# The transposed loads of the next token tile are issued one tile earlier

## The chip, the cores and the metric

The kernel runs on all eight cores of one Trainium2 chip. Each core computes one sequence of the batch on its own, with all the weights; nothing is exchanged between cores. The metric is device time in microseconds of the slowest core.

## The reference

One transformer layer for X of shape (8, 4096, 1024), float32: attention with one head, then eight experts (two chosen per token) and a shared one, each of the two halves followed by a layernorm.

```python
Q = X @ W_q + b_q;  K = X @ W_k + b_k;  V = X @ W_v + b_v        # 1024 x 1024 each
A = softmax(einsum('bsd,btd->bst', Q, K) / sqrt(1024), axis=2)
x = layernorm(X + einsum('bst,btv->bsv', A, V))

# experts: D = 1024, H = 1408, E = 8, top 2
scores = softmax(x @ gate_w.T);  idx = top_k(scores + gate_b, 2)
rw = scores at idx, 0 elsewhere
y = sum_e rw[:, e] * (silu((x @ w1[e] + b1[e]) * (x @ w3[e] + b3[e])) @ w2[e] + b2[e])
z = silu((x @ sw1 + sb1) * (x @ sw3 + sb3)) @ sw2 + sb2
out = layernorm(x + y + z)
```

## The kernel before

It has three stages, each behind a barrier of all engines. Stage 1 makes K, V and Q of the 4096 tokens. Stage 2 does attention and the first layernorm for 32 blocks of 128 tokens, and writes the result twice to device memory, as float32 (x2_scr) and as bf16 (x2b_scr). Stage 3, which the change touches, does the experts, and starts at about 2133 us.

Stage 3 works on four tiles of TT = 1024 tokens (`for tt in range(ntile)`, line 734). For each tile:

- SP issues eight transposing loads (lines 737 to 741). Each brings 1024 tokens by 128 features of x2b_scr, transposed, into `x2fm[xslot]`, with `xslot = tt % 2`; x2fm has two buffers. As all eight write the one buffer, each waits on SP for the one before.
- SP then issues the load of the float32 rows into y_sb (line 742). y_sb is one buffer, so this waits for the output stores of the tile before. In the profile its source is named x_scr.
- Gating (lines 750 to 815), for eight groups of 128 tokens (j): eight small matmuls of x2fm with the gate weights into one of two p3o banks (L759), a copy to SBUF (L762), an exp on ScalarE (L768), and then a chain of small DVE instructions that finds the two largest scores (L787 to L814). DVE and PE work through the groups in order, PE at most two groups ahead.
- Nine experts (line 817): for 11 blocks of hidden features and two halves of the tile, eight matmuls with w1 (L836) and eight with w3 (L844) into the four p3h banks, on DVE L850 and L856, on ScalarE the silu (L860). After the first expert the term of b2 is added to y_sb (L888). Then the matmuls with w2 (L900) and the sum into y_sb (L907; L913 for the shared expert).
- Eight layernorms of y_sb in place (the lines of `_emit_layernorm`, 187 to 232; L230 is its last instruction), each followed by a store of 128 rows to out on SP (line 925).

A single dispatcher records every instruction in program order and puts it at the end of its engine's list. `Buf` objects hold the last writer and the readers of a buffer, and from them come the waits (`_deps`, `_resolve`). Each engine works through its list in order. So does SP: a load whose wait isn't met holds everything behind it. All SP loads and stores are recorded at lines 53 to 60, which is where the profile shows them: L56 is a transposing load, L60 any other. The weights are loaded from POOL (`load_w13`, `load_w2e`): w1 and w3 of the next expert at the start of each expert, into two pairs of buffers, w2 behind each expert, into a single one.

Of the kernel before, what the change touches and what calls it, by code (L numbers as in the profile page):

```python
# [234 lines left out]
def build_core_program(cfg):  # L235
# [5 lines left out]
    TT = cfg["TT"]  # L241
# [4 lines left out]
    ndc = D // 128  # L246
# [4 lines left out]
    ntile = S // TT  # L251
# [32 lines left out]
    x2b_scr = nc.dram_tensor("x2b_scr", [S, D], BF16, kind="Internal").ap()  # L284
# [16 lines left out]
    ch_xf = [Chan(prog, "sync", f"ch_xf{i}") for i in range(2)]  # L301
# [12 lines left out]
    b_x2bscr = [Buf(f"x2b_scr{t}") for t in range(ntile)]  # L314
# [58 lines left out]
    for dc in range(ndc):  # L373
# [5 lines left out]
                reads=[b_gw, b_idf], writes=[b_pf[bank]])  # L379
# [3 lines left out]
                reads=[b_pf[bank]], writes=[b_gwt])  # L383
# [3 lines left out]
            reads=[b_ones, b_gb], writes=[b_pf[0]])  # L387
    prog.op("vector", lambda E_: E_.tensor_copy(gbrep[:], pf[0][0:128, 0:E]),
            reads=[b_pf[0]], writes=[b_gbrep])

    for (stage, bstage, dest, bdest) in ((b1stage, b_b1s, b1c, b_b1c),
                                         (b3stage, b_b3s, b3c, b_b3c)):
        for hc in range(nhc):
# [5 lines left out]
                    reads=[bstage, b_idf], writes=[b_pf[bank]])  # L399
# [4 lines left out]
                    reads=[b_pf[bank]], writes=[bdest])  # L404

    for (bsrc, dest, bdest) in ((bq_sb, bqc, b_bqc), (bk_sb, bkc, b_bkc)):
        for kc in range(nkc):
# [5 lines left out]
                    reads=[b_bqkv, b_idf], writes=[b_pf[bank]])  # L413
# [3 lines left out]
                    reads=[b_pf[bank]], writes=[bdest])  # L417
    prog.op("vector",
            lambda E_: E_.tensor_scalar(bqc[:], bqc[:], float(scale), None, OP.mult),
            reads=[b_bqc], writes=[b_bqc])  # L420

    for (c0, cl) in splits(DK, 512):
# [4 lines left out]
                reads=[b_ones, b_bqkv], writes=[b_pf[bank]])  # L427
# [3 lines left out]
                reads=[b_pf[bank]], writes=[b_bvrep])  # L431
# [16 lines left out]
    for (w_d_, w_sb_, b_w_) in ((wk_d, wk_sb, b_wk), (wv_d, wv_sb, b_wv),  # L448
# [3 lines left out]
                    writes=[b_w_])  # L452
# [10 lines left out]
    for blk in range(ntb):  # L463
# [3 lines left out]
                   writes=[b_xblk])  # L467
        for dc in range(ndc):
            bank = dc % 2
            for tc in range(4):  # L470
# [4 lines left out]
                        reads=[b_xblk, b_idb], writes=[b_bf16b[bank]])  # L475
# [3 lines left out]
                    reads=[b_bf16b[bank]], writes=[b_xfm])  # L479

        for kc in range(nkc):
            bank = kc % 3
            for dc in range(ndc):
# [6 lines left out]
                        reads=[b_wk, b_xfm], writes=[b_f32b[bank]])  # L490
# [4 lines left out]
                    reads=[b_f32b[bank], b_bkc], writes=[b_ksb])  # L495

        for tc in range(4):
            for (v0, vl) in splits(DK, 512):
                bank = (tc * 2 + v0 // 512) % 3
                for dc in range(ndc):  # L500
# [6 lines left out]
                            reads=[b_wv, b_xfm], writes=[b_f32b[bank]])  # L507
# [5 lines left out]
                        reads=[b_f32b[bank], b_bvrep], writes=[b_vsb])  # L513

        for kc in range(nkc):
            bank = kc % 3
            slot = kc % 2
            for dc in range(ndc):
# [6 lines left out]
                        reads=[b_wq, b_xfm], writes=[b_f32b[bank]])  # L525
# [4 lines left out]
                    reads=[b_f32b[bank], b_bqc], writes=[b_qstage[slot]])  # L530
            ch_qs[slot].dma(q_scr[kc, :, t0:t0 + 512], qstage[slot][:],
                            reads=[b_qstage[slot]], writes=[b_qscr])
# [142 lines left out]
    x2fm = [sb(f"x2fm{i}", [128, ndc * TT], BF16, p3) for i in range(2)]  # L675
# [17 lines left out]
    b_x2fm = [Buf(f"x2fm{i}") for i in range(2)]  # L693
# [35 lines left out]
    def load_w2e(e, tt):  # L729
        ch_w2[(e + tt) % 2].dma(w2_sb[:].rearrange("p (c d) -> p c d", c=nhc),  # L730
                                w2_d[e].rearrange("(c p) d -> p c d", p=128),
                                writes=[b_w2])

    for tt in range(ntile):
        tb0 = tt * TT
        xslot = tt % 2
        for dc in range(ndc):
            ch_xf[xslot].dma(x2fm[xslot][:, dc * TT:(dc + 1) * TT],
                             x2b_scr[tb0:tb0 + TT, dc * 128:(dc + 1) * 128],
                             reads=[b_x2bscr[tt]], writes=[b_x2fm[xslot]],  # L740
                             transpose=True)
        ch_y.dma(y_sb[:].rearrange("p (j d) -> p j d", j=nj),
                 x2_scr[tb0:tb0 + TT, :].rearrange("(j p) d -> p j d", p=128),
                 reads=[b_x2scr[tt]], writes=[b_ysb])
# [5 lines left out]
        for j in range(nj):  # L750
            gb_ = ops_[j % 2]
            b_gb_ = b_ops[j % 2]
            for dc in range(ndc):
                prog.op("tensor",
                        lambda E_, o=gb_[:, 0:E],
                        l=x2fm[xslot][:, dc * TT + j * 128: dc * TT + (j + 1) * 128],
                        r=gwt[:, dc * E:(dc + 1) * E],
                        st=(dc == 0), sp=(dc == ndc - 1):
                        E_.matmul(o, l, r, start=st, stop=sp),  # L759
                        reads=[b_x2fm[xslot], b_gwt], writes=[b_gb_])  # L760
            prog.op("vector", lambda E_, i=gb_[:, 0:E], br=b_gb_:
                    E_.tensor_copy(lg[:], i),  # L762
                    reads=[b_gb_], writes=[b_lg])
            prog.op("vector",
                    lambda E_: E_.reduce_max(gstat[:, 0:1], lg[:], AX, negate=True),
                    reads=[b_lg], writes=[b_gstat])
            prog.op("scalar",
                    lambda E_: E_.activation(eg[:], lg[:], AF.Exp,  # L768
                                             bias=gstat[:, 0:1], scale=1.0),
                    reads=[b_lg, b_gstat], writes=[b_eg])  # L770
            prog.op("vector",
                    lambda E_: E_.reduce_sum(gstat[:, 1:2], eg[:], AX),
                    reads=[b_eg], writes=[b_gstat])
            prog.op("vector", lambda E_: E_.reciprocal(gstat[:, 2:3], gstat[:, 1:2]),
                    reads=[b_gstat], writes=[b_gstat])
            sc_ap = rw_all[:, j * E:(j + 1) * E]
            prog.op("vector",
                    lambda E_, o=sc_ap: E_.tensor_scalar(o, eg[:], gstat[:, 2:3],
                                                         None, OP.mult),
                    reads=[b_eg, b_gstat], writes=[b_rw])  # L780
            prog.op("vector",
                    lambda E_, o=sc_ap: E_.tensor_tensor(biased[:], o, gbrep[:],
                                                         OP.add),
                    reads=[b_rw, b_gbrep], writes=[b_biased])
            for e in range(E):
                prog.op("vector",
                        lambda E_, e=e: E_.tensor_scalar(gtmp[:], biased[:],  # L787
                                                         biased[:, e:e + 1],
                                                         None, OP.is_gt),
                        reads=[b_biased], writes=[b_gtmp])  # L790
                prog.op("vector",
                        lambda E_, e=e: E_.reduce_sum(rankb[:, e:e + 1], gtmp[:], AX),
                        reads=[b_gtmp], writes=[b_rankb])
            for e in range(1, E):
                prog.op("vector",
                        lambda E_, e=e: E_.tensor_scalar(gtmp[:, 0:e],
                                                         biased[:, 0:e],
                                                         biased[:, e:e + 1],
                                                         None, OP.is_equal),
                        reads=[b_biased], writes=[b_gtmp])  # L800
                prog.op("vector",
                        lambda E_, e=e: E_.reduce_sum(gstat[:, 3:4], gtmp[:, 0:e], AX),
                        reads=[b_gtmp], writes=[b_gstat])
                prog.op("vector",
                        lambda E_, e=e: E_.tensor_tensor(rankb[:, e:e + 1],
                                                         rankb[:, e:e + 1],
                                                         gstat[:, 3:4], OP.add),
                        reads=[b_gstat, b_rankb], writes=[b_rankb])
            prog.op("vector",
                    lambda E_: E_.tensor_scalar(gtmp[:], rankb[:], float(TOPK),  # L810
                                                None, OP.is_lt),
                    reads=[b_rankb], writes=[b_gtmp])
            prog.op("vector",
                    lambda E_, o=sc_ap: E_.tensor_tensor(o, o, gtmp[:], OP.mult),  # L814
                    reads=[b_gtmp, b_rw], writes=[b_rw])

        for e in range(EE):
            wsel, bsel = w13_sb[wslot(e, tt)], b_w13[wslot(e, tt)]
# [5 lines left out]
            for hc in range(nhc):  # L824
                for cc in range(ncol):
# [4 lines left out]
                    for dc in range(ndc):  # L830
# [6 lines left out]
                                reads=[bsel[0], b_x2fm[xslot]], writes=[bp1])  # L837
                    for dc in range(ndc):
# [6 lines left out]
                                reads=[bsel[1], b_x2fm[xslot]], writes=[bp3])  # L845
# [5 lines left out]
                            reads=[bp1, b_b1c], writes=[b_t1r[tsl]])  # L851
# [5 lines left out]
                            reads=[bp3, b_b3c, b_t1r[tsl]], writes=[b_t1r[tsl]])  # L857
# [3 lines left out]
                            reads=[b_t1r[tsl]], writes=[b_hsb])  # L861

            if e == 0:
                for j in range(nj):
# [3 lines left out]
                            reads=[b_rw], writes=[b_rwp])  # L868
# [3 lines left out]
                            reads=[b_rwp, b_rwp_one, b_idb], writes=[b_rtp])  # L872
                prog.op("vector",
                        lambda E_: E_.tensor_copy(rwt[0:EE, 0:TT], rtp[0:EE, 0:TT]),
                        reads=[b_rtp], writes=[b_rwt])
                for j in range(nj):
                    for (v0, vl) in splits(D, 512):
# [6 lines left out]
                                reads=[b_rwt, b_b2all], writes=[b_ops[ob]])  # L884
# [4 lines left out]
                                reads=[b_ops[ob], b_ysb], writes=[b_ysb])  # L889

            for j in range(nj):
                for (v0, vl) in splits(D, 512):
                    ob = (j * ((D + 511) // 512) + v0 // 512) % 2
                    for hc in range(nhc):
# [6 lines left out]
                                reads=[b_hsb, b_w2], writes=[b_ops[ob]])  # L901
                    if e < E:
# [5 lines left out]
                                reads=[b_ops[ob], b_rw, b_ysb], writes=[b_ysb])  # L908
                    else:
# [4 lines left out]
                                reads=[b_ops[ob], b_ysb], writes=[b_ysb])  # L914
# [58 lines left out]
```

How the kernel before makes its waits and increments, by code:

```python
    def _resolve(self, eng, deps):  # L98
        wm = self.wm[eng]
        own = ("e", eng)
        for t in deps:
            if t.key == own and eng == "tensor":
                continue
            if wm.get(t.key, 0) >= t.val:
                continue
            wm[t.key] = t.val
            t.needed = True
            self.cmds[eng].append(
                lambda E, t=t: E.wait_ge(t.sem, t.ival))
# [36 lines left out]
    def finalize(self, end_toks):  # L146
        for t in end_toks:
            self.cmds["sync"].append(
                lambda E, s=t.sem, v=t.val: E.wait_ge(s, v))
        for e, toks in self.toks.items():
            n = 0
            for t in toks:
                if t.needed:
                    n += 1
                t.ival = n
        with self.nc.Block() as block:
            @block.tensor
            def _(eng):
                for f in self.cmds["tensor"]:
                    f(eng)
            @block.vector
            def _(eng):
                for f in self.cmds["vector"]:
                    f(eng)
            @block.scalar
            def _(eng):
                for f in self.cmds["scalar"]:
                    f(eng)
            @block.sync
            def _(eng):
                for f in self.cmds["sync"]:
                    f(eng)
            @block.gpsimd
            def _(eng):
                for f in self.cmds["gpsimd"]:
                    f(eng)
```

## Time and profile before

| | us |
|---|---|
| median of the three runs shown | 7255.3 |
| the three runs | 7216.2, 7255.3, 7674.0 |
| the profiled execution: device time | 7253.9 |
| its span on the slowest core, core 7 | 7252.4 |
| spans of the other cores | 7201.2 to 7237.8 |
| mean granted TensorE clock of the cores | 0.887 to 0.892 |

PE is the matmul engine, PEld its weight loads, DVE VectorE, ACT ScalarE, POOL GpSimd, SP the queue of SyncE. Times in a timeline are microseconds from the start of the span. L56 is line 56 of the kernel. "[idle before <-releaser]" is how long the engine had been idle and what ended it. The granted clock is in parts of the full 2.4 GHz; 0.50 is the lower level of 1.2 GHz.

### The profile page before, as it was taken

To read this page: it belongs to the slowest core of one execution; us is meant where nothing else is said; L and a number is where in the kernel's file an instruction comes from. 1 tells how busy PE (TensorE), PEld (TensorE's weight loads), DVE (VectorE), ACT (ScalarE), POOL (GpSimd) and SP (SyncE) were. 2 spreads that over 40 slices of the span, in tenths; PEclk is the share of its full clock that TensorE was granted. 3 is DMA by queue.
4 is the path that set the end of the run, shared out by engine and by line. 5 is a ranking of instruction groups with operands and counts; after the bars stand their busy time and mean duration, and the time that the engine had idled before them with its cause. 6 is when DMAs were issued, how large, how long until landed. Compare 5 with 4: busy or idle time off the path is not lost.

```text
span 7252.4 us, 73802 instructions; the slowest of 8 cores (7201.2 to 7252.4 us)
## 1 busy us (share of the span) xinstructions
PE 5719.5 (79%) x26324; PEld 2559.0 (35%) x26324; DVE 2992.7 (41%) x5512; ACT 748.4 (10%) x1121; POOL 128.4 (2%) x156
## 2 busy tenths in 40 slices
PE   5997676676651999997199999729999962999996
PEld 2433232232320444443044444304444431444442
DVE  2335444444433434333443333344333334433334
ACT  0001101101100111111011111101111110111111
POOL 0000000000000000000000000000000000000000
PEclk9788888888875999998599999859999986999998
DMA  3110101111033235445223443522444351244531
GB/s 63 38 38 27 35 27 35 28 34 35 27 63 78 48 58 87 69 75 87 67 48 65 80 78 67 97 57 48 68 77 82 63 102 53 48 73 72 88 57 40
DMA packets 233110, 431.79 MB, mean 60 GB/s; under 512 B 72327, under 2 KB 80648, under 8 KB 232750
## 3 DMA queue, kind: packets, MB, share of 16 engines
q0 software_dynamic: 138128, 334.52, 27.6%
q1 hardware_dynamic: 94622, 92.54, 4.1%
q8 instruction: 217, 3.56, 0.2%
q14 instruction: 143, 1.17, 0.1%
HBM read 694.44 MB, written 50.33 MB: 103 GB/s over the span
## 4 chain that ended last, share of the span: by engine, by line
PE 77%; DVE 10%; DMA 7%; issue 4%; ACT 1%; DVEq 1%; SPq 0%; ACTq 0%; POOL 0%; POOLq 0%
PE p3o L900 19%; PE p3h L836 19%; PE p3h L844 19%; PE p2s L589 7%; PE p2o L641 7%; DMA x2fm<-x2b_scr 3%; PE p1f L489 2%; DMA qblk<-q_scr 2%; DMA out<-y_sb 2%; PE p1f L506 2%; PE p1f L524 2%; DVE at_sb L624 1%; DVE gtmp L787 1%; DVEq L109 1%; DMA xblk<-x 1%
## 5 line engine op out<-in xcount | busy, mean ns | idle before, releaser
L836 PE MATMUL p3h<-x2fm,w 128*128 128x512 bf16 x6336 | 1509.4, 381 | 113.7 <-DVE t1r L850 113.7
L844 PE MATMUL p3h<-x2fm,w 128*128 128x512 bf16 x6336 | 1500.6, 380 | 0.0
L900 PE MATMUL p3o<-w_sb,h_sb 128*128 128x512 bf16 x6336 | 1383.8, 381 | 64.8 <-ACT h_sb L860 63.9
L836 PEld LDWEIGHTS p3h<-x2fm,w 128*128 128x128 bf16 x6336 | 622.0, 98 | 868.8 <-issue 128.9
L900 PEld LDWEIGHTS p3o<-w_sb,h_sb 128*128 128x128 bf16 x6336 | 619.7, 98 | 828.9 <-issue 95.6
L856 DVE SCALAR_TENSOR_TENSOR t1r<-p3h,b3c,t1r 128x512 f32<-128x512 f32 x792 | 594.3, 750 | 767.8 <-PE p3h L844 766.9
L850 DVE TENSOR_SCALAR t1r<-p3h,b1c 128x512 f32<-128x512 f32 x792 | 594.4, 750 | 767.4 <-PE p3h L836 767.4
L844 PEld LDWEIGHTS p3h<-x2fm,w 128*128 128x128 bf16 x6336 | 621.4, 98 | 752.3 <-issue 8.7
L860 ACT ACTIVATE h_sb<-t1r 128x512 bf16<-128x512 f32 x792 | 499.3, 630 | 3581.4 <-DVE t1r L856 3569.7
L589 PE MATMUL p2s<-k_sb,qblk 128*128 128x512 bf16 x2048 | 513.5, 418 | 394.5 <-DMA qblk<-q_scr 394.5
L907 DVE SCALAR_TENSOR_TENSOR y_sb<-p3o,rw_all,y_sb 128x512 f32<-128x512 f32 x512 | 384.2, 750 | 904.3 <-PE p3o L900 904.3
L759 PE MATMUL p3o<-gwt,x2fm 128*128 128x8 bf16 x256 | 10.8, 168 | 669.4 <-DMA x2fm<-x2b_scr 428.0
L641 PE MATMUL p2o<-v_sb,at_sb 128*128 128x512 bf16 x2048 | 496.0, 407 | 23.9 <-DVE at_sb L624 23.9
L589 PEld LDWEIGHTS p2s<-k_sb,qblk 128*128 128x128 bf16 x2048 | 214.1, 106 | 693.9 <-issue 509.0
L593 DVE TENSOR_REDUCE stats<-p2s 128x1 f32<-128x512 f32 x256 | 177.0, 692 | 390.5 <-PE p2s L589 390.0
L641 PEld LDWEIGHTS p2o<-v_sb,at_sb 128*128 128x128 bf16 x2048 | 209.7, 103 | 300.9 <-issue 97.6
L759 PEld LDWEIGHTS p3o<-gwt,x2fm 128*128 128x128 bf16 x256 | 9.2, 104 | 672.6 <-issue 672.6
L646 DVE SCALAR_TENSOR_TENSOR x2pre<-p2o,st,xres 128x512 f32<-128x512 f32 x64 | 48.0, 751 | 335.3 <-PE p2o L641 335.3
L198 ACT ACTIVATE sqtmp<-x2pre 128x512 f32<-128x512 f32 x64 | 40.4, 630 | 1340.4 <-DVE x2pre L646 1293.3
L597 DVE CAST s_sb<-p2s 128x512 bf16<-128x512 f32 x256 | 174.0, 680 | 0.0
L620 PE MATMUL p2a<-idb,a_sb 128*128 128x128 bf16 x1024 | 96.4, 223 | 85.8 <-DVE at_sb L624 62.6
L489 PE MATMUL p1f<-xfm,wk_sb 128*128 128x512 bf16 x512 | 136.8, 438 | 6.0 <-DVE xfm L478 6.0
(100 smaller groups left out, 2012.8 us busy)
## 6 DMA issues: line engine op xcount, KB each, us to landing
w<-w1s POOLq DMA_DIRECT2D x36, 2816.0 KB, 38.3
w<-w3s POOLq DMA_DIRECT2D x36, 2816.0 KB, 51.0
w_sb<-w2s POOLq DMA_DIRECT2D x36, 2816.0 KB, 21.9
xres<-x SPq DMA_DIRECT2D x32, 512.0 KB, 6.5
x_scr<-x2stage SPq DMA_DIRECT2D x32, 512.0 KB, 3.3
y_sb<-x_scr SPq DMA_DIRECT2D x4, 4096.0 KB, 14.3
out<-y_sb SPq DMA_DIRECT2D x32, 512.0 KB, 5.1
xblk<-x POOLq DMA_DIRECT2D x8, 1024.0 KB, 10.1
```

The lines of the kernel that those rows point to most:

```text
L489: E_.matmul(o, l, r, start=st, stop=sp),
L589: E_.matmul(o, l, r, start=st, stop=sp),
L593: E_.reduce_max(o, i, AX, negate=True),
L597: i=sbank[bank][:]: E_.tensor_copy(o, i),
L641: E_.matmul(o, l, r, start=st, stop=sp),
L836: E_.matmul(o, l, r, start=st, stop=sp),
L844: E_.matmul(o, l, r, start=st, stop=sp),
L850: E_.tensor_scalar(o, i, bb, None, OP.add),
L856: E_.scalar_tensor_tensor(o, i, bb, t1, OP.add, OP.mult),
L860: i=t1r[tsl][:]: E_.activation(o, i, AF.Silu),
L900: E_.matmul(o, l, r, start=st, stop=sp),
L907: E_.scalar_tensor_tensor(o, i, rc, o, OP.mult, OP.add),
```

## The change

The eight transposing loads go into a function `load_xf(tt)`. Tile 0 still issues its own at the start of the tile. Those of every other tile are issued in the tile before it, behind that tile's gating in program order and ahead of its experts. On SP this puts the eight loads of tile tt + 1 directly behind the y_sb load of tile tt and ahead of the output stores of tile tt. Buffers, sizes and semaphores are the same.

```diff
+    def load_xf(tt):
+        xs = tt % 2
+        tb = tt * TT
+        for dc in range(ndc):
+            ch_xf[xs].dma(x2fm[xs][:, dc * TT:(dc + 1) * TT],
+                          x2b_scr[tb:tb + TT, dc * 128:(dc + 1) * 128],
+                          reads=[b_x2bscr[tt]], writes=[b_x2fm[xs]],
+                          transpose=True)
+
     for tt in range(ntile):
         tb0 = tt * TT
         xslot = tt % 2
-        for dc in range(ndc):
-            ch_xf[xslot].dma(x2fm[xslot][:, dc * TT:(dc + 1) * TT],
-                             x2b_scr[tb0:tb0 + TT, dc * 128:(dc + 1) * 128],
-                             reads=[b_x2bscr[tt]], writes=[b_x2fm[xslot]],
-                             transpose=True)
+        if tt == 0:
+            load_xf(0)
         ch_y.dma(y_sb[:].rearrange("p (j d) -> p j d", j=nj),
                  x2_scr[tb0:tb0 + TT, :].rearrange("(j p) d -> p j d", p=128),
                  reads=[b_x2scr[tt]], writes=[b_ysb])
@@ behind the gating loop @@
+
+        if tt + 1 < ntile:
+            load_xf(tt + 1)
 
         for e in range(EE):
```

## Rows read from the trace of the kernel before

**Rows 1.** The page: PE's busy line, and the chain's shares by engine.

```profile
PE 5719.5 (79%) x26324; PEld 2559.0 (35%) x26324; DVE 2992.7 (41%) x5512; ACT 748.4 (10%) x1121; POOL 128.4 (2%) x156
...
PE 77%; DVE 10%; DMA 7%; issue 4%; ACT 1%; DVEq 1%; SPq 0%; ACTq 0%; POOL 0%; POOLq 0%
```

**Rows 2.** Stretches of stage 3: us; busy of PE, PEld, DVE, ACT, POOL; clock; DMA.

```profile
2342.00:3404.00 1062.00, 1037.12 (x4744) 464.73 (x4744) 415.65 (x563) 126.12 (x199) 22.63 (x24) 0.99 0.39 66
3404.00:3475.00 71.00, 0.00 (x0) 0.00 (x0) 34.66 (x73) 15.36 (x33) 2.83 (x3) 0.51 0.89 174
3475.00:3504.00 29.00, 0.00 (x0) 0.00 (x0) 0.00 (x0) 0.00 (x0) 0.00 (x0) 0.50 0.43 93
3504.00:3604.00 100.00, 10.98 (x96) 5.60 (x96) 62.23 (x361) 2.42 (x8) 0.00 (x0) 0.55 0.11 42
```

**Rows 3.** Timeline of DVE and PE from tile 0 to tile 1: start, us, instruction.

```profile
3473.86 0.81 DVE L230 TENSOR_SCALAR y_sb<-y_sb,lst 128x1024 f32<-128x1024 f32 x1 [0.18 <-DVE lst L226]
...
3504.68 0.17 DVE L762 COPY lg<-p3o 128x8 f32<-128x8 f32 x1 [30.01 <-PE p3o L759]
...
3603.52 0.75 DVE L850 TENSOR_SCALAR t1r<-p3h,b1c 128x512 f32<-128x512 f32 x1
...
3604.41 3.33 PE L836 MATMUL p3h<-x2fm,w 128*128 128x512 bf16 x8 [28.94 <-DVE t1r L850]
```

**Rows 4.** Timeline of the SP queue at the same boundary.

```profile
3412.80 62.28 SPq L60 DMA_DIRECT2D out<-y_sb  x8
3475.13 26.81 SPq L56 DMA_TRANSPOSE x2fm<-x2b_scr  x8
3502.03 0.52 SPq L60 DMA_DIRECT2D y_sb<-x_scr  x1
```

**Rows 5.** The chain: the second transpose of tile 0, the first of tile 1.

```profile
2138.13 25.63 DMA x2fm<-x2b_scr
...
3475.13 3.88 DMA x2fm<-x2b_scr
```

**Rows 6.** Timeline of DVE: the first L762 of tiles 2 and 3.

```profile
4769.02 0.17 DVE L762 COPY lg<-p3o 128x8 f32<-128x8 f32 x1 [31.92 <-PE p3o L759]
...
6033.13 0.17 DVE L762 COPY lg<-p3o 128x8 f32<-128x8 f32 x1 [31.09 <-PE p3o L759]
```

**Rows 7.** Waits of the whole span: us in total, times, longest.

```profile
DVE lg L762 <- PE p3o L759: 202.0, 4, 109.0
```

**Rows 8.** DMA issues, 3404 to 3604: count, KB each, median us to landing.

```profile
out<-y_sb SPq DMA_DIRECT2D x8, 512.0 KB, 8.3
y_sb<-x_scr SPq DMA_DIRECT2D x1, 4096.0 KB, 13.9
w_sb<-w2s POOLq DMA_DIRECT2D x1, 2816.0 KB, 24.6
...
w<-w3s POOLq DMA_DIRECT2D x1, 2816.0 KB, 59.7
x2fm<-x2b_scr SPq DMA_TRANSPOSE x8, 3.3
```

**Rows 9.** Timeline in tile 1: the first L888 on DVE, the first L900 on PE.

```profile
3682.81 1.48 DVE L888 TENSOR_TENSOR y_sb<-y_sb,p3o 128x512 f32<-128x512 f32 x2 [0.90 <-PE p3o L883]
...
3694.77 5.51 PE L900 MATMUL p3o<-w_sb,h_sb 128*128 128x512 bf16 x14 [0.21 <-DVE y_sb L888]
```

**Rows 10.** Timeline of the SP queue in tile 0.

```profile
2239.14 0.56 SPq L60 DMA_DIRECT2D y_sb<-x_scr  x1
```

**Rows 11.** Timeline of the POOL queue: the first weight load after 2138.

```profile
2473.81 1.06 POOL L60 DMA_DIRECT2D w_sb<-w2s  x1 [335.68 <-PE p3o L900]
```

**Rows 12.** Waits as in rows 7, of core 2 and of core 3.

```profile
DVE lg L762 <- PE p3o L759: 191.1, 4, 105.5
...
DVE lg L762 <- PE p3o L759: 205.2, 4, 109.1
```

**Rows 13.** A stretch of eight experts of tile 0, columns as in rows 2.

```profile
2474.00:3361.00 887.00, 872.96 (x4033) 394.38 (x4032) 346.62 (x463) 109.71 (x174) 22.44 (x24) 1.00 0.47 79
```

## The prediction

> **What bounds the kernel now.** I read the page first. PE, the engine that does the matmuls, is busy 79% of the span, and the chain that ended last runs over PE for 77% of it; 10% of the chain is DVE and 7% DMA [rows 1]. So the question for any change is whether it touches PE's work or the stretches in which PE has none. The table of stretches answers it for the third stage. Each tile of 1024 tokens has an expert part of about 1063 us in which the granted clock is 0.99 of full speed and PE is busy 1037 us. Then come three stretches almost without PE at a clock of 0.50, which is the lower level, 1.2 GHz: 71 us, 29 us and 100 us [rows 2]. The timeline of DVE and PE over such a boundary says what they are. The 71 us are the eight layernorms of the finished tile, on DVE; the 100 us are the gating of the next tile, again on DVE. Between them, from the last L230, which starts at 3473.86 and takes 0.81 us, to the first L762 at 3504.68, DVE does nothing: its idle time before that L762 is 30.01 us, and what ended it is PE's L759, the first gating matmuls [rows 3].
>
> What ends that gap is in two more views. The SP queue issues eight output stores up to 3475, then eight transposing loads of x2fm, then the load of y_sb at 3502.03 [rows 4]. And the chain has the eight transposes one behind the other, the first at 3475.13 for 3.88 us [rows 5], eight of them until the y_sb load at 3502.03 [rows 4] and a little on; each waits for the one before, since all write one buffer. The same gap stands at the other two boundaries: DVE sat idle 31.92 us before the L762 at 4769.02 and 31.09 us before the one at 6033.13 [rows 6]. With 30.01 us at the first [rows 3] these are 93.0 us. The waits confirm it: DVE L762 waited 202.0 us in four waits, the longest 109.0 us, at tile 0 [rows 7]; the other three are 93.0 us.
>
> **The change part by part.** It removes no instruction and adds none. 24 of the 32 transposes move.
>
> 1. *The eight transposes of tiles 1 to 3 leave the boundary.* Before, they stand on SP behind the stores of the tile before, of which the last waits for the last layernorm. Now those of tile tt+1 stand ahead of the stores of tile tt, behind the y_sb load of tt. At the end of tile tt the data has been there for some thousand us. The two first groups of gating matmuls then need only the p3o banks, which the last L913 of the experts frees, and run while DVE does the layernorms. When the last L230 ends, L762 follows at once. Adjacent DVE instructions stand about 0.1 us apart, so a boundary gives back its idle time less 0.1 us: 29.9 + 31.8 + 31.0 = 92.7 us. Nothing else is between L230 and L762.
>
> 2. *Does the gain reach the end?* The gating is a DVE chain: the first L850 comes at 3603.52, 98.8 us after the first L762, and PE's first expert matmul that waits for it starts at 3604.41 [rows 3]. PE has filled the four p3h banks ahead of that and waited 28.94 us for L850 to empty one [rows 3]. So DVE sets the start of the experts, and all of it moves forward by the gap. The expert part itself is bound by PE, busy 1037 of 1062 us [rows 2], and moves as a block. Nothing late waits in it: of the weight loads that POOL issues when the last expert is done, about 3404, w2 takes 24.6 us and the last one 59.7 [rows 8], so all are in by 3466, and w2, the first to be used, is wanted only at 3694.77 [rows 9], about 3664 after the change.
>
> 3. *The y_sb load.* At a boundary it no longer waits for the transposes, but it still waits for the last store to land (median 8.3 us [rows 8], issued when L230 ends at 3474.7), so it starts near 3483 where it started at 3502. It takes 13.9 us alone [rows 8] and is wanted by the first L888 at 3682.8 [rows 9], after the change about 3653. The cover is 170 us. Cost: nothing.
>
> 4. *The transposes in the new place.* Alone they take 3.3 us each [rows 8]. The worst that the trace has is 25.63 us, at 2138 [rows 5], in tile 0, when the weight loads of two experts are under way. In the new place they run right behind the issue of the y_sb load. For tile 0 that is after 2239.14 [rows 10], and the next weight loads are not issued before 2473.81 [rows 11]. Even eight at 25.6 us are 205 us, and over 1000 us are there. Cost: between 0 and nothing that ends up on the path. What they could do to the y_sb load: if both share the DMA engines and the load is stretched as the worst transpose was, 25.6 / 3.3 = 7.8 times, it takes 108 us and is still inside its 170. So both ends are 0; I take 0.
>
> 5. *SP and the queues.* Behind the moved transposes SP has only the stores of tile tt, a thousand us later. The moved transposes' own first wait is for the buffer x2fm[(tt+1)%2], whose last reader was the expert part of tile tt-1, done by then. POOL issues the weights and is not touched. Tile 0's own x2fm load and the last tile's layernorm stay as they are: no gain there.
>
> The time of a transpose is the whole price here, so it is worth weighing. The row has 3.3 us for 256 KB, some 80 GB/s, since each waits for the one before. The Trainium skill (Advanced Engine Details and Errata, X-Bar Transpose (TRN2)) expects 350 to 400 GB/s of such transfers, near those of a plain copy; by that estimate eight would take 5.6 us and the change would give only 17 us in all, a time of 7237. The trace has the gap itself at 30 us, and the trace decides.
>
> **The sum.** 7253.9 us, the profiled execution's own time (its span is 7252.4), less 92.7 gives 7161. The slowest core is core 7; the others wait 191 (core 2) to 205 us (core 3) at L762 in all, 105 to 109 us of it at tile 0 [rows 12], so their three gaps are 86 to 96 us, and core 7 stays the slowest. The profiled time is within 2 us of the median, 7255.3; of the three runs shown the fastest took 7216.2, and the same gain from there ends at 7123. About 2% is what a measurement of this kernel can tell from no change; the forecast of 1.3% lies inside that.
>
> **The rivals.**
>
> *A: the change does not do what it says.* If something held the transposes on SP until the end of the tile, the gap would stay: 7254. The wait for their buffer and the thousand us above speak against it: I find no wait of theirs that ends late. Chance 0.04.
>
> *B: part of the gain turns into another wait.* After the last L230 some other input of the gating or of the experts could end last, at one or two of three boundaries: 7185 to 7220. The stores landing late is the one candidate, and L762 does not depend on them; PE had its four banks filled 28.94 us before they were wanted [rows 3]. Chance 0.06.
>
> *C: the y_sb load comes late, and it ends slower.* The transposes now follow its issue at once, and tile 0's transposes beside the weights show what sharing can cost, 25.6 us for 3.3 [rows 5, 8]. This decides only from a load of over 170 us, 12 times the 13.9 of the row; to end over 2% slower it would need 170 + (145 + 93) / 3, some 250 us, at each boundary: 7254 + 145 = 7399. The packets behind it can't be that many, 2 MB beside its 4 MB. Chance 0.01.
>
> *D: the clock.* With the pause of PE 30 us shorter, the granted clock in the dense stretches might be lower. Price: the expert parts are 4 x 1063 us; one per cent of clock is 43 us, so it cancels the gain at 2.2% and makes the kernel slower by 2% (7399) from 5.6%. Against it: 887 us without any pause ran at a clock of 1.00 in this trace [rows 13], so a pause of 200 or of 170 us isn't what it lives on. The Trainium skill (TensorE: Matmul & The Clock Gate, Seeing it yourself) names a limiter at 13/16 of the clock once three cores of a die run dense matmuls; all eight do here, at 1.00, so no row shows it. By that rule at work only after the change, an estimate from the page's figure has the expert parts grow by 3/13 of 4252: 7161 + 981 = 8142. Chance of D 0.03, of which 0.02 beyond 2%.
>
> *E: a larger gain*, over 145 us and so under 7109. The layernorm stretch is the only other slack: of its 71 us DVE is busy 34.7 [rows 2], and the rest is waits for ScalarE and for the stores. 52 us more would be 17 a boundary, and nothing in those waits is touched. Chance 0.02.
>
> The forecast itself has 0.84; its own range is 7123 (the fastest run shown less 93) to 7175 (the median less the smallest core's 86, and some scatter). For 8 in 10 I take 7112 to 7205: the low end allows 96 us and another 8 us of scatter under the fastest run, the high end takes in half of the gain lost. Faster by over 2%: 0.03 (E and scatter). Slower by over 2%: 0.04 (C, D, and what I don't see). Within 2%: 0.93.
>
> **What the profile after would show.** L762 no longer waits for L759 except at tile 0 (109 us in one wait, not 202.0 in four). Four x2fm issues of eight each on SP, of which the second starts near 2240 and the others right behind a y_sb load. Two groups of gating matmuls near 3403, during the layernorms. The second stretch of rows 2 missing, the others unchanged: 71 us, 100 us, 1063 us at 0.99. The chain's DMA share falls from 7% by 1.3 points. The forecast is wrong if the layernorm or gating stretch is longer, if L888 waits for a DMA, or if the expert part is not 1063 us.

## The result, and the profile after

| | before | changed |
|---|---|---|
| median of all runs, us | 7335.0 (10 runs) | 7166.9 (8 runs) |
| lowest | 7216.2 | 7136.5 |
| ratio, 95% interval | | 0.9876 (0.984 to 0.991) |
| the same, in a later set on one chip | | 0.9881 (0.982 to 0.994) |

The changed kernel is 1.2% faster, and both intervals leave out 1. Some executions of every kernel here are lengthened on one die at a lower granted clock (0.81 on cores 2 and 3 from 5200 to 5600 us of the first profiled execution of the changed kernel, 1.00 on the other six); the ratios leave them out, the medians do not, and below I read only cores that are not concerned. For the changed kernel that is a second profiled execution, of which core 0 is the slowest, with a span of 7123.5 us.

The stretches of core 0 around the boundary from tile 0 to tile 1 (columns as in [rows 2]):

```profile
2304.00:3367.00 1063.00, 1028.94 (x4645) 463.91 (x4741) 418.89 (x579) 125.97 (x199) 22.64 (x24) 0.99 0.39 66
3367.00:3440.00 73.00, 1.58 (x21) 0.92 (x19) 34.77 (x74) 15.33 (x33) 2.83 (x3) 0.54 0.87 169
3440.00:3539.00 99.00, 10.60 (x79) 5.20 (x80) 61.99 (x360) 2.40 (x8) 0.00 (x0) 0.55 0.24 69
3539.00:4602.00 1063.00, 1031.08 (x4665) 464.98 (x4760) 418.11 (x566) 126.49 (x200) 24.01 (x26) 0.99 0.39 66
```

The empty stretch of 29 us is gone; gating takes 99 us where it took 100, and the expert part is 1063 us at the same clock. The stretch with the layernorms is cut at 73 us, with the last 1.58 us of matmuls in it, against 71: from the first L189 to the end of the last L230 it is 70.8 us here and was 69.8 on core 7 before. The timeline of PE and then of DVE at that boundary (L765 is the former L759, L768 the former L762, L859 the former L850, L909 the former L900):

```profile
3359.69 8.36 PE L909 MATMUL p3o<-w_sb,h_sb 128*128 128x512 bf16 x37
3367.89 0.34 PE L765 MATMUL p3o<-gwt,x2fm 128*128 128x8 bf16 x8
3369.06 0.34 PE L765 MATMUL p3o<-gwt,x2fm 128*128 128x8 bf16 x8 [0.83 <-DVE y_sb L922]
3440.09 0.35 PE L765 MATMUL p3o<-gwt,x2fm 128*128 128x8 bf16 x8 [70.68 <-DVE lg L768]
```

```profile
3439.05 0.81 DVE L230 TENSOR_SCALAR y_sb<-y_sb,lst 128x1024 f32<-128x1024 f32 x1 [0.18 <-DVE lst L226]
3439.78 0.16 DVE L768 COPY lg<-p3o 128x8 f32<-128x8 f32 x1
...
3538.79 0.75 DVE L859 TENSOR_SCALAR t1r<-p3h,b1c 128x512 f32<-128x512 f32 x1
```

Two groups of gating matmuls run right behind the last expert, the second as soon as L922 (the former L913) has emptied its bank. L768 stands 0.73 us behind the start of L230, with no idle time before it; [rows 3] had 30.01 us there. The first L859 follows 99.0 us later, as before. The SP queue, whole stage 3:

```profile
2099.96 105.29 SPq L56 DMA_TRANSPOSE x2fm<-x2b_scr  x8
2205.31 0.57 SPq L60 DMA_DIRECT2D y_sb<-x_scr  x1
2205.93 36.13 SPq L56 DMA_TRANSPOSE x2fm<-x2b_scr  x8
3376.94 63.33 SPq L60 DMA_DIRECT2D out<-y_sb  x8
3442.62 0.38 SPq L60 DMA_DIRECT2D y_sb<-x_scr  x1
3443.15 35.46 SPq L56 DMA_TRANSPOSE x2fm<-x2b_scr  x8
...
5907.06 0.38 SPq L60 DMA_DIRECT2D y_sb<-x_scr  x1
```

Eight transposes take 35 to 36 us on the queue here, against 26.8 in [rows 4]. The y_sb load beside them makes the difference: with nine sets ahead of that load (below) a set takes 243.41 / 9 = 27.0 us. They have a thousand us. The last tile has none behind its y_sb load. And the waits of DVE for the gating matmuls, where [rows 7] had 202.0 us in four (on core 7, which now has 109.9 in one):

```profile
DVE lg L768 <- PE p3o L765: 108.0, 1, 108.0
```

The fairest measure is stage 3 alone, from the first transposing load to the end of the span, which leaves out stages 1 and 2 with their own scatter. Before, the eight cores took 5108 to 5123 us, 5113.8 in the mean; changed, 5020 to 5027, in the mean 5024.2. The difference is 89.6 us. The third profiled execution of the changed kernel, in the later set, has 5028.3 in the mean, so the gain is 85 to 90 us.

### The profile page after: what moved, and what is told of

Same layout as the page of the kernel before. It is cut to its first block, busy times and chain, and to the rows that moved or that the text cites. A ratio compares the mean times of both kernels' runs of the same rounds, so it can differ in the third digit from the quotient of the medians.

```text
span 7500.5 us, 73802 instructions; the slowest of 8 cores (7094.0 to 7500.5 us)
## 1 busy us (share of the span) xinstructions
PE 6076.2 (81%) x26324; PEld 2642.2 (35%) x26324; DVE 2992.9 (40%) x5512; ACT 747.4 (10%) x1121; POOL 128.4 (2%) x156
## 4 chain that ended last, share of the span: by engine, by line
PE 78%; DVE 9%; DMA 6%; issue 4%; ACT 1%; DVEq 1%; SPq 0%; ACTq 0%; POOL 0%; POOLq 0%
PE p3o L909 20%; PE p3h L845 20%; PE p3h L853 20%; PE p2s L589 7%; PE p2o L641 7%; DMA out<-y_sb 2%; PE p1f L489 2%; DMA qblk<-q_scr 2%; PE p1f L506 1%; DMA x2fm<-x2b_scr 1%; DVE at_sb L624 1%; DMA q_scr<-qstage 1%; DVE gtmp L793 1%; DVEq L109 1%; PE p1f L524 1%
## 5 line engine op out<-in xcount | busy, mean ns | idle before, releaser
L845 PE MATMUL p3h<-x2fm,w 128*128 128x512 bf16 x6336 | 1642.1, 406 | 110.6 <-DVE t1r L859 110.6
L853 PE MATMUL p3h<-x2fm,w 128*128 128x512 bf16 x6336 | 1636.5, 405 | 0.0
L909 PE MATMUL p3o<-w_sb,h_sb 128*128 128x512 bf16 x6336 | 1526.3, 409 | 64.7 <-ACT h_sb L869 63.8
L845 PEld LDWEIGHTS p3h<-x2fm,w 128*128 128x128 bf16 x6336 | 651.9, 103 | 964.1 <-issue 547.9
L909 PEld LDWEIGHTS p3o<-w_sb,h_sb 128*128 128x128 bf16 x6336 | 653.1, 103 | 937.7 <-issue 535.6
L853 PEld LDWEIGHTS p3h<-x2fm,w 128*128 128x128 bf16 x6336 | 652.4, 103 | 854.0 <-issue 436.8
L859 DVE TENSOR_SCALAR t1r<-p3h,b1c 128x512 f32<-128x512 f32 x792 | 594.3, 750 | 895.3 <-PE p3h L845 895.3
L765 PE MATMUL p3o<-gwt,x2fm 128*128 128x8 bf16 x256 | 11.2, 168 | 572.9 <-DVE lg L768 449.6
L765 PEld LDWEIGHTS p3o<-gwt,x2fm 128*128 128x128 bf16 x256 | 9.5, 103 | 575.8 <-issue 575.3
L620 PE MATMUL p2a<-idb,a_sb 128*128 128x128 bf16 x1024 | 96.3, 223 | 86.2 <-DVE at_sb L624 62.6
L627 DVE TENSOR_REDUCE st<-a_sb 128x1 f32<-128x4096 bf16 x32 | 141.1, 4408 | 0.0
```

Source lines behind the costliest of these rows:

```text
L859: E_.tensor_scalar(o, i, bb, None, OP.add),
```

## Experiments

T is the theory of the prediction: the gain is the idle time of DVE between the last layernorm and the gating, three times, and nothing else. Each ratio is to the kernel before on the same chip; where none is given, there are too few executions for an interval, and stage 3 decides, as above.

**The changed kernel again.** In the first profiled execution of it core 7 had a span of 7111.0 us, 141 under the 7252.4 of before. Is that all the change?

> The changed kernel once more, beside the next three. Theory T (the gain is the idle time of VectorE between the last layernorm and the gating, three times 30 us, and nothing else): stage 3, from the first transposing load to the end, is 89 to 95 us shorter than the 5119 us of the kernel before; L762 waits for the gating matmuls once, about 105 us, at tile 0. Rival S (the part of the gain that the spans show beyond 93 us belongs to the change too): stage 3 shorter by 120 us or more. Ratio to before 0.987 under T.

Stage 3 is 89.6 us shorter, so T. The other 52 us lie ahead of stage 3, in code that the change doesn't touch. The stretch from 0 to 515 us, stage 1, of core 7, first before and then changed:

```profile
0.00:515.00 515.00, 427.33 (x1842) 189.98 (x1843) 175.44 (x306) 0.00 (x0) 9.46 (x16) 0.88 0.23 45
```

```profile
0.00:515.00 515.00, 413.79 (x1969) 191.91 (x1970) 194.96 (x338) 4.99 (x2) 9.46 (x16) 0.96 0.24 49
```

At a granted clock of 0.96 for 0.88 it did 1969 matmuls for 1842 in the same time, a lead of 127, or some 35 us at the 515 / 1842 = 0.28 us that one took before; stage 3 began at 2080.7 instead of 2133.0. Other cores of the execution before began it at 2093 to 2126. A kernel with the change in it shows both: with five sets of transposes (below), which leaves stage 1 alone too, core 3 began stage 3 at 2120.8, where it began at 2060.5 in the second profiled execution of the changed kernel. Stage 1 of core 3 with five sets:

```profile
0.00:515.00 515.00, 428.37 (x1829) 189.84 (x1830) 174.02 (x304) 0.00 (x0) 9.46 (x16) 0.87 0.23 45
```

So it is scatter, and S falls.

**One boundary.** Tile 1 alone is loaded early:

```diff
-        if tt == 0:
-            load_xf(0)
+        if tt != 1:
+            load_xf(tt)
 ...
-        if tt + 1 < ntile:
-            load_xf(tt + 1)
+        if tt == 0:
+            load_xf(1)
```

> Only tile 1's transposing loads are issued early; those of tiles 2 and 3 stay where they were. T: a third of the gain, 30 us, ratio 0.996, and the copy of the gating sums waits three times (105, 31, 31 us; 167 in all). Rival R (the gain comes from something that one early load already brings, such as SP or the DMA engines being free at the start): most of the 93 us, ratio 0.988.

The waits of core 2:

```profile
DVE lg L768 <- PE p3o L765: 168.1, 3, 106.2
```

168.1 us in three waits, 167 expected; stage 3 took 5078 to 5098 us, 5087 in the mean: 27 us off 5113.8. So the gain comes boundary by boundary, and R falls.

**The y_sb load first, nothing early.** `load_xf(tt)` stands behind the y_sb load at the start of tiles 1 to 3.

> Nothing is issued a tile early; at the start of tiles 1 to 3 the y_sb load stands ahead of the eight transposes instead of behind them. T: the transposes now also wait for the last store to land (8 us) and share with a 4 MB load (14 us), so the idle time per boundary grows from 31 to 45 to 53 us: 40 to 65 us slower than before, ratio 1.006 to 1.009. Rival Y (the change pays because y_sb arrives earlier): faster than before, ratio 0.987 to 0.995.

The waits of core 3, and its SP queue at the first boundary:

```profile
DVE lg L770 <- PE p3o L767: 237.7, 4, 109.9
```

```profile
3431.56 0.38 SPq L60 DMA_DIRECT2D y_sb<-x_scr  x1
3431.99 36.21 SPq L56 DMA_TRANSPOSE x2fm<-x2b_scr  x8
```

The three gaps are 127.8 us together, 42.6 each, and stage 3 took 5150 to 5160 us on cores 0 to 3, 42 more than before. Slower, as T has it. The gap grew by some 12 and not by 14 to 22 us. Both terms were priced too high: sharing with the y_sb load costs the eight transposes 36.2 less 26.8, 9.4 us, where I took 14, and the wait for the last store is shorter than the 8 us I allowed: in the changed kernel above the load is issued at 3442.62, 2.8 us behind the last L230. The fastest execution of this kernel took 7259.9 us, 1.002 of the kernel before, under the 1.006 to 1.009 expected; from the 42 us of stage 3 it is 1.006. An earlier y_sb alone costs, so Y falls.

**How much y_sb's cover is.** Two kernels move the transposes of the next tile ahead of the y_sb load and issue them several times over, to put a known delay on it:

```diff
+        if tt + 1 < ntile:
+            for _ in range(9):     # five in the other kernel
+                load_xf(tt + 1)
         ch_y.dma(...)
 ...
-        if tt + 1 < ntile:
-            load_xf(tt + 1)
```

> The changed kernel, with the eight transposes of the next tile moved ahead of the y_sb load and issued nine times over (8 x 9 x 3.3 = 240 us of transposes ahead of each y_sb load; the data is the same each time). T (the y_sb load has a cover of 170 us): tiles 1 and 2, and tile 0, stall at the first sum into y_sb by 240 + 14 - 170 = 84 us each, so about 250 us slower than the changed kernel, ratio to it 1.035. Rival (something else hides it, or the extra traffic hurts elsewhere): no stall at the first sum into y_sb, or a longer expert part.

> The same with five sets (134 us of transposes ahead of each y_sb load, 148 us with the load, under the cover of 170). T: no wait for the y_sb load anywhere, stage 3 within 10 us of the changed kernel's 5024. Rival C of the prediction (transposes in this place can make the y_sb load late): a stall at the first sum into y_sb already here.

With nine sets, core 2 at the first boundary, and what the first sum into y_sb (L898, the former L888) waited for:

```profile
3478.28 243.41 SPq L56 DMA_TRANSPOSE x2fm<-x2b_scr  x72
3721.78 0.53 SPq L60 DMA_DIRECT2D y_sb<-x_scr  x1
```

```profile
DMA y_sb<-x_scr: 233.9, 3
```

Three stalls of 78 us where 84 were expected (76 to 87 on the other cores), and stage 3 at 5239 to 5276 on cores 0 to 3, 231 us more than in the changed kernel where 250 were expected. With five sets, in the one execution that was made, there is no wait for the y_sb load in any tile, and stage 3 took 5020 to 5033. From the start of the transposes to the landing it is 243 + 14 = 257 us with nine sets, less a stall of 78: y_sb is wanted some 179 us after the last store is issued, 176 after its own load is issued in the changed kernel, which uses 14 of them. The changed kernel itself says the same: issued at 3442.62, and the first sum into y_sb of tile 1, on core 0, 175.9 us later:

```profile
3618.50 1.48 DVE L897 TENSOR_TENSOR y_sb<-y_sb,p3o 128x512 f32<-128x512 f32 x2 [0.90 <-PE p3o L892]
```

Rival C was a mechanism that exists, and it was far from its point.

**The gating spread through the experts.** The claim that DVE's order alone sets the start of the experts is tested by taking the gating of tiles 1 to 3 out of the boundary:

```diff
+    def gate_ops(tt, j, gb_, b_gb_):      # one gating group as a list
+        ...                               # into rw_all[tt % 2]
 ...
+            slots = (spread(gate_ops(tt + 1, e - 1, gps, b_gps))
+                     if e > 0 and tt + 1 < ntile else [])
             for hc in range(nhc):
                 for cc in range(ncol):
                     ...                   # L836 to L860 as before
+                    if slots:
+                        for f in slots.pop(0):
+                            f()
```

> The changed kernel, with the gating of tiles 1 to 3 taken out of the boundary: its small instructions are spread through experts 1 to 8 of the tile before, three VectorE instructions behind each pair of matmul groups, with a p3o-like bank of its own and two rw_all buffers (and rwt at half its size, in two halves, to fit). T (VectorE's order sets the start of the experts, and the expert part has room on VectorE): three stretches of 99 us go, the expert part stays 1063 us within 10, so 7161 less 297 plus up to 30: 6864 to 6895, ratio 0.946 to 0.951. Rival V (VectorE has no room in the expert part, the chain's waits stall PE there): the expert part grows by as much as the gating was, 1150 us and more, ratio 0.98 or above.

Ratio 0.9491 (0.945 to 0.953). PE at the first boundary of core 1 (L878 is the former L836):

```profile
3399.95 1.89 PE L886 MATMUL p3h<-x2fm,w 128*128 128x512 bf16 x8
3466.25 3.57 PE L878 MATMUL p3h<-x2fm,w 128*128 128x512 bf16 x8 [64.40 <-DVE t1r L892]
```

```profile
2340.00:3394.00 1054.00, 1028.72 (x4780) 462.63 (x4779) 462.66 (x919) 145.69 (x219) 22.64 (x24) 0.99 0.39 66
3394.00:3466.00 72.00, 7.84 (x37) 3.33 (x35) 35.26 (x74) 15.33 (x33) 2.83 (x3) 0.58 0.87 172
```

PE now fills its banks right behind the experts and waits only for the 72 us of layernorms. DVE is busy 463 us in the expert part where it had 419 (the stretch shown leaves out the first 9 us of that part). From the first stores of tile 0 to those of tile 1 it is 1136.1 us (SP queue, 3403.83 to 4539.96) against 1232.4 on core 0 of the changed kernel, 96.3 us less. Stage 3 took 4727 to 4740 us, 4734.8 in the mean: 289.4 of three times 99.0 us came back, and the four expert parts together grew by some 8 us. From their first DVE instruction to the first layernorm, in the mean of the cores, tile 1 grew most, from 1062.5 to 1066.7. V falls.

**Tile 0's transposes without the weights beside them.** The first weight load names `x2fm[0]` as read, and so GpSimd's queue waits for it.

> The changed kernel, with the first weight loads of stage 3 (w1, w3, w2 of expert 0 and w1, w3 of expert 1) held on GpSimd until tile 0's eight transposes have landed. T (those transposes are slow, up to 26 us each, only because the weight loads run beside them): 8 x 3.4 = 27 us instead of 106 to 110, and since the weights then take some 66 to 95 us beside a gating of 99 us, most of it reaches the end: 60 to 80 us off the changed kernel, ratio to before 0.976 to 0.979. Rival (the first transposes are slow for another reason, such as being the first after the barrier, or the weights then come late): 106 us stay or PE waits for w1, ratio 0.986 or above.

The chain of core 6, in tile 0:

```profile
2136.80 3.30 DMA x2fm<-x2b_scr
2140.16 3.21 DMA x2fm<-x2b_scr
2143.43 3.20 DMA x2fm<-x2b_scr
2146.69 5.48 DMA x2fm<-x2b_scr
```

[rows 5] had 25.63 us for one of them. From the first to the landing of the last it is 29.3 us here (2127.07 to 2156.33), where core 7 before had 108.5 (2133.02 to 2241.56). Stage 3 took 4945 to 4958 us, 4953 in the mean: 71 us off the changed kernel. It was the sharing that made them slow.

**The layernorm stretch.** y_sb becomes eight `Buf` objects, one for each 128 tokens, each store with a semaphore of its own.

> The changed kernel, with y_sb tracked as eight row groups instead of one buffer (and a semaphore for each of the eight stores), so that a layernorm no longer waits for the store of the group before to land. T (the layernorm stretch at a boundary, 71 us, is eight chains of 6.7 us plus the waits for stores): 54 us for each stretch, 15 to 18 us less at three boundaries and 5 at the end, 50 to 60 us in all, ratio to before 0.979 to 0.981. Rival (the stores are not what the stretch waits for, or the gating moves up and meets another wait): under 15 us in all.

The SP queue of core 7:

```profile
3357.86 47.38 SPq L60 DMA_DIRECT2D out<-y_sb  x8
```

47.4 us from the first store to the last where the changed kernel had 63.3, and stage 3 at 4968 to 4975 us, 4972 in the mean: 52 us off, within T. By the two fastest executions of each, 7057 and 7076 us beside 7238 and 7250, the ratio is 0.976, under the 0.979 to 0.981 expected; stage 3 began early in the profiled one, at 2065 to 2081 us.

**All together, and the size of the effect.** The three further edits in one kernel, and the changed kernel once more beside it.

> The changed kernel with the three further edits at once: gating spread through the experts, weights of stage 3 held behind tile 0's transposes, y_sb tracked by row group. T (the stalls lie one behind the other on the path and add up): stage 3 = 5024 less 290 (gating), 72 (tile 0's transposes) and 52 (stores) = 4610 us, ratio to before 0.918 to 0.926. Rival (they overlap, so that one edit takes what another had given): stage 3 above 4640.

> The changed kernel in more rounds, for the size of a 1.3% change beside its scatter. T: ratio to before 0.985 to 0.990, with an interval that leaves out 1 by far; if the forecast's assumption held that about 2% is what can be told here, the interval would reach 1.

All together: stage 3 took 4606 to 4614 us, 4608.7 in the mean, where the sum of the parts gave 4610. The stalls lie one behind the other and add up. The ratio is 0.9329 (0.929 to 0.937), which I had put at 0.918 to 0.926. In this set the kernel before took 7204 to 7228 us and this one 6715 to 6751. My range asks for 6613 to 6693 us, so, with 4610 for stage 3, a start of it at 2003 to 2083; on the slowest core of the profiled execution it began at 2103.3. The miss lies in that start, not in stage 3. The kernel is faster than both others. The changed kernel's interval, 0.982 to 0.994, leaves out 1.

## Why the prediction was right in its sum and wrong in what can be told

- **The boundary (part 1).** Forecast 92.7 us, measured 89.6 in stage 3; the gap is gone at all three boundaries and the one-boundary kernel had a third. The two numbers are not of the same cores: 92.7 is core 7's gap, and core 7's stage 3 went from 5119.4 to 5027.2 us, by 92.2. The gaps of the eight cores before are 85.6 to 96.1 us, 91.0 in the mean, which gives 90.7 for the 89.6. The 1 us left is in the layernorm stretches, where L230 waits for the stores, 48.1 us a core in the mean before, 49.7 changed and 52.1 in the third profiled execution, whose stage 3 is 4 us longer. Whether the change or scatter lengthens that wait stays open. Core 7, before and then changed:

```profile
DVE y_sb L230 <- DMA out<-y_sb: 49.5, 15, 4.8
```

```profile
DVE y_sb L230 <- DMA out<-y_sb: 51.9, 18, 3.8
```

- **Does it reach the end (part 2).** Yes: the first L859 is 99.0 us behind the first L768, forecast 98.8. With the gating spread the experts start right behind the last layernorm, so nothing but DVE's order holds them.
- **The y_sb load (part 3).** Forecast cover 170 us, measured 176. It starts at 3442.62, 3 us behind the last L230, not 8: the wait for the store was priced too high.
- **The transposes in the new place (part 4).** No cost, 36 us on their queue. The reason I gave for the 25.63 us, weight loads beside them, was only argued; holding the weights back showed it.
- **The rate of a transpose.** By the 350 to 400 GB/s of the Trainium skill (Advanced Engine Details and Errata, X-Bar Transpose (TRN2)) the gain would have been 17 us, by estimate. The trace was right to decide: tile 0's transposes with the weight loads held back, one behind the other, take 3.1 to 3.3 us each for six of the eight on core 6, and 5.48 and 4.10 for the last two.
- **Rivals.** A and B did not come. C has its point near 176 us and the load takes 14. D: the granted clock of the expert part stayed 0.99 with the pause of PE some 30 us shorter. E: the slack in the layernorm stretch is real, 52 us, but it takes an edit of its own.
- **The time.** 7166.9 for 7161, inside 7112 to 7205, and the ratio 0.9876 for the 1.3% of the sum. That the times agree within 6 us is in part luck: over the five executions of each kernel that the ratio counts, the means are 7243.1 and 7153.1. The forecast started 11 us above the first of these, and the median of all eight lies 14 us above the second. What agrees is the difference of the means, 90.0 us. And core 7 did not stay the slowest: in the second profiled execution it is core 0, since the start of stage 3 scatters more than the gaps differ.
- **What failed** is the last step of the sum, from 1.3% to what can be told. "About 2% is what a measurement of this kernel can tell from no change; the forecast of 1.3% lies inside that" took a bound for the resolution. The intervals are 0.4% and 0.6% to either side, and the change lies clear of them. The executions of the kernel before that count in the later set spread from 7203.7 to 7228.1, 0.3%; in the first set it was 7216.2 to 7265.6, 0.7%. With a sum that rested on one idle time, read three times, I should have said that the kernel gets faster by 1.3% and that this will show. The 0.93 for "within 2%" was right as a bound on size, and it hid the direction.

## What to carry to other kernels

Where an engine works through its list in order, look for the idle time in front of the first instruction behind a stage change, see which queue it waits for, and ask what stands ahead of the transfer in that queue; the gain of moving it is that idle time, read once per boundary. Then give the engine's order itself the same look: here the gating behind the gap was worth three times the gap, and moving small instructions into a stretch in which their engine is busy 40% cost some 8 us in four such stretches of 1063. A forecast smaller than a round bound is still a forecast with a sign.

## What the runs showed of the hardware

Stage 1, which no kernel here changes, had a granted clock of 0.88 in one execution of core 7 and 0.96 in another, and the start of stage 3 moved from 2133.0 to 2080.7: 52 us, more than half of the effect looked for, of which the clock of stage 1 has some 35, by the matmuls that it was ahead. A comparison of spans would have read 141 us for a gain of 90. The transposes beside weight loads took up to 25.63 us, with these held back mostly 3.2, a factor of eight, and beside a load on their own queue 36 us for eight instead of 27.
